# A block-recurrent ViT layer: query products moved to GpSimd, plane sums moved to VectorE

## The diff under test

GpSimd now forms state times query (`query_product`), with the query copied by ScalarE from PSUM to SBUF and scaled on the way (`take_query`). GpSimd's two folds are gone: VectorE reduces all eight planes in one reduction for each half (`read_out`). The state has two buffers in turns, the sum is written into the next one and tanh works in place, so tanh no longer waits for the query product. The gate is kept in SBUF in place of PSUM. The engines' lists are reordered: the query projection goes to the end of the turn before, `take_retrieved(n + 1, 0)` goes ahead of `squash(n, 1)`, `gate` moves a turn earlier and to a later place in it, the weight products are done in six blocks and two, and none of them ahead of the turn.

```diff
--- before.py
+++ after.py
@@ -49,7 +49,7 @@
 ROOT_TURNS = {2: 1, 5: 2}
 NORM_TURNS = {2: 2, 5: 3, 9: 4}
 FOLD_TURN = 2
-FOLD_CUTS = (2, 4, 6)
+FOLD_CUT = 6
 LAST_TURN = STEPS + 4
 
 
@@ -122,13 +122,13 @@
         norm = sb("norm", [P, STEPS, BLOCKS])
         nrecip = sb("nrecip", [P, STEPS, BLOCKS])
 
-        state = sb("state", [P, HALVES, HALF])
-        total = sb("total", [P, HALVES, HALF])
+        state = sb("state", [P, 2, HALVES, HALF])
         ret_prod = sb("ret_prod", [P, HALVES, HALF])
         out_prod = sb("out_prod", [P, HALVES, HALF])
         deltaT = sb("deltaT", [P, HALVES, P])
-        out_half = sb("out_half", [P, HALVES, HALF // 2])
+        qry = sb("qry", [P, 2, DIM])
         read_sum = sb("read_sum", [P, 2, DIM])
+        gate_s = sb("gate_s", [P, 2, DIM])
 
         h2 = sb("h2", [P, STEPS, DIM])
         sum2 = sb("sum2", [P, STEPS])
@@ -177,7 +177,7 @@
         ret_done, retT_ready, dT_out, del_ready = sem("ret_done"), sem("retT_ready"), sem("dT_out"), sem("del_ready")
         outer_done, sum_done, state_new = sem("outer_done"), sem("sum_done"), sem("state_new")
         qry_ready, outp_done = sem("qry_ready"), sem("outp_done")
-        folded_once, folded_twice, read_ready = sem("folded_once"), sem("folded_twice"), sem("read_ready")
+        qry_taken, read_ready = sem("qry_taken"), sem("read_ready")
         silu_ready, gated_ready = sem("silu_ready"), sem("gated_ready")
         h2_ready, nmean2_ok, stat2_ok, ve2_ok = sem("h2_ready"), sem("nmean2_ok"), sem("stat2_ok"), sem("ve2_ok")
         rstd2_ok, shift2_ok = sem("rstd2_ok"), sem("shift2_ok")
@@ -302,19 +302,20 @@
                 if n > 1:
                     gp.wait_ge(retT_ready, two(n - 2, h))
                 tt(ret_prod[:, h].rearrange("p (c i) -> p c i", i=BLK),
-                   state[:, h].rearrange("p (c i) -> p c i", i=BLK),
+                   state[:, (n - 1) % 2, h].rearrange("p (c i) -> p c i", i=BLK),
                    key[:, n, h * HKEY:(h + 1) * HKEY].unsqueeze(2).broadcast_to([P, HKEY, BLK]),
                    ALU.mult).then_inc(ret_done, 1)
 
-            def fold_read(n, h):
-
-                gp.wait_ge(outp_done, two(n, h))
+            def query_product(n, h):
+
+                gp.wait_ge(state_new, two(n, h))
+                gp.wait_ge(qry_taken, n + 1)
                 if n > 0:
-                    gp.wait_ge(read_ready, n)
-                a = out_half[:, h]
-                tt(a, out_prod[:, h, 0:HALF // 2], out_prod[:, h, HALF // 2:HALF], ALU.add).then_inc(folded_once, 1)
-                gp.wait_ge(folded_once, two(n, h))
-                tt(a[:, 0:HALF // 4], a[:, 0:HALF // 4], a[:, HALF // 4:HALF // 2], ALU.add).then_inc(folded_twice, 1)
+                    gp.wait_ge(read_ready, two(n - 1, h))
+                tt(out_prod[:, h].rearrange("p (c i) -> p c i", i=BLK),
+                   state[:, n % 2, h].rearrange("p (c i) -> p c i", i=BLK),
+                   qry[:, n % 2, h * HKEY:(h + 1) * HKEY].unsqueeze(2).broadcast_to([P, HKEY, BLK]),
+                   ALU.mult).then_inc(outp_done, 1)
 
             def layer_norm2(m):
                 gp.wait_ge(ve2_ok, m + 1)
@@ -326,26 +327,26 @@
             unit_key(0)
             unit_key(1)
             for n in range(LAST_TURN + 1):
+                if has(n - 1):
+                    query_product(n - 1, 1)
+                if has(n - 3):
+                    layer_norm2(n - 3)
+                if n in WEIGHT_TURNS:
+                    weights(WEIGHT_TURNS[n])
                 if has(n + 1):
                     retrieve(n + 1, 0)
-                if has(n - 1):
-                    fold_read(n - 1, 1)
-                if n in WEIGHT_TURNS:
-                    weights(WEIGHT_TURNS[n])
                 if n in ROOT_TURNS:
                     gains(ROOT_TURNS[n])
                 if n > 0 and n in EXP_TURNS:
                     exponential(EXP_TURNS[n])
+                if has(n):
+                    query_product(n, 0)
                 if n not in (0, 2) and has(n + 2):
                     unit_key(n + 2)
                 if has(n + 1):
                     retrieve(n + 1, 1)
                 if n in (0, 2):
                     unit_key(n + 2)
-                if has(n - 2):
-                    layer_norm2(n - 2)
-                if has(n):
-                    fold_read(n, 0)
                 if n == 0:
                     exponential(EXP_TURNS[n])
 
@@ -412,7 +413,6 @@
                     pe.wait_ge(e_ready, CHUNKS)
                 if pair == 7:
                     pe.wait_ge(key_ready, 6)
-                    pe.wait_ge(h2_ready, 1)
                 for i in range(PAIR):
                     s = pair * PAIR + i
                     pe.wait_ge(xt_in[s // CHUNK], 16)
@@ -454,7 +454,8 @@
                 if n == 0:
                     pe.wait_ge(proj_ready, 3)
                 else:
-                    pe.wait_ge(outp_done, two(n - 1, 1))
+                    pe.wait_ge(qry_taken, n)
+                    pe.wait_ge(xt_in[n // CHUNK], 16)
                 project(qry_b[:, 0:DIM], "q", n).then_inc(qry_ready, 1)
 
             def turn_normal(m):
@@ -470,9 +471,7 @@
                 g = m // PER_GROUP
                 pe.wait_ge(xn2T_ready, m + 1)
                 pe.wait_ge(wc_ready, KT * (g + 1))
-                if m + 3 < STEPS:
-                    pe.wait_ge(h2_ready, m + 4)
-                else:
+                if m > 0:
                     pe.wait_ge(y_done, m)
                 for k in range(KT):
                     mm(mix_b[:, 0:DIM], xn2T[:, m % RING, k * P:(k + 1) * P], wc[:, g % WC_RING, k, :], start=(k == 0), stop=False,
@@ -515,31 +514,27 @@
             score(1)
             keys(2)
             for n in range(LAST_TURN + 1):
-                u, before = fold_in(n), fold_in(n - 1)
+                before = fold_in(n - 1)
                 if 0 < n < STEPS:
                     retrieved(n, 1)
                     value(n, 1)
                     delta(n, 1)
                 if before is not None:
-                    fold(before, FOLD_CUTS[0] if before > 0 else 0, FOLD_CUTS[1])
+                    fold(before, 0, FOLD_CUT)
                 if 0 < n < CHUNKS - 1:
                     score(n + 1)
                 for pair in KEYS_MID.get(n, []):
                     keys(pair)
-                if has(n):
-                    query(n)
-                if has(n + 1):
-                    value(n + 1, 0)
-                if before is not None:
-                    fold(before, FOLD_CUTS[1], FOLD_CUTS[2])
+                if n == 0:
+                    query(0)
                 if 0 < n < CHUNKS - 1:
                     energies(n + 1)
                 if has(n + 1):
                     retrieved(n + 1, 0)
+                    value(n + 1, 0)
+                    delta(n + 1, 0)
                 if before is not None:
-                    fold(before, FOLD_CUTS[2], OT)
-                if has(n + 1):
-                    delta(n + 1, 0)
+                    fold(before, FOLD_CUT, OT)
                 if has(n - 5):
                     feed_forward(n - 5)
                 if before is not None:
@@ -548,10 +543,10 @@
                     energies(1)
                 if has(n - 3):
                     turn_normal(n - 3)
+                if has(n + 1):
+                    query(n + 1)
                 for pair in KEYS_END.get(n, []):
                     keys(pair)
-                if u is not None and u > 0:
-                    fold(u, 0, FOLD_CUTS[0])
 
 
         @block.scalar
@@ -615,19 +610,21 @@
                     act.wait_ge(outer_done, two(0, h))
                 else:
                     act.wait_ge(sum_done, two(n - 1, h))
-                    act.wait_ge(outp_done, two(n - 1, h))
-                fn(state[:, h], upd[:] if n == 0 else total[:, h], ACT.Tanh).then_inc(state_new, 1)
+                mine = state[:, n % 2, h]
+                fn(mine, upd[:] if n == 0 else mine, ACT.Tanh).then_inc(state_new, 1)
+
+            def take_query(n):
+                act.wait_ge(qry_ready, n + 1)
+                act.wait_ge(gain_ok, batch_of(n) + 1)
+                if n > 1:
+                    act.wait_ge(outp_done, two(n - 2, 1))
+                fn(qry[:, n % 2], qry_b[:, 0:DIM], ACT.Copy, scale=gain[:, n:n + 1]).then_inc(qry_taken, 1)
 
             def gate(m):
-                act.wait_ge(read_ready, m + 1)
-                if m >= 4:
-                    act.wait_ge(y_done, m - 3)
-                elif m >= 1:
-                    act.wait_ge(key_ready, STEPS // PAIR)
-                    act.wait_ge(h2_ready, m)
-                else:
-                    act.wait_ge(key_ready, 6)
-                fn(mix_b[:, DIM:2 * DIM], read_sum[:, m % 2], ACT.Silu).then_inc(silu_ready, 1)
+                act.wait_ge(read_ready, two(m, 1))
+                if m >= 2:
+                    act.wait_ge(h2_ready, m - 1)
+                fn(gate_s[:, m % 2], read_sum[:, m % 2], ACT.Silu).then_inc(silu_ready, 1)
 
```

(55 more changed lines are left out.)

## The computation

```python
# 1. token weighting: a softmax over an axis of length 1
h = (x * softmax(tanh(x @ W1 + b1) @ W2 + b2, axis=1)[..., None]).sum(axis=1)
# 2. recurrence over the 16 steps, for each lane 32 blocks of an 8x8 state S
k, v, q = layernorm(h) @ W_k.T, layernorm(h) @ W_v.T, layernorm(h) @ W_q.T
def step(S, k, v, q):
    k_norm = k / (norm(k, axis=-1) + 1e-6)
    retrieved = einsum('bnij,bnj->bni', S, k_norm)
    S_new = tanh(S + einsum('bni,bnj->bnij', v - retrieved, k_norm))
    Sq = einsum('bnij,bnj->bni', S_new, q)
    return S_new, Sq * silu(Sq)
h = h + out
# 3. eight linear pairs, one for each two steps, with no nonlinearity between them
h = h + ((layernorm(h) @ W1g.T + b1g) @ W2g.T + b2g)
```

## Baseline

| what | before |
|---|---|
| measured time, median of 3 runs | 217.21 us (217.19 to 219.18) |
| profiled execution, span of the slowest core | 216.5 us (cores 209.3 to 216.5) |
| TensorE busy | 183.5 us (85%) |
| VectorE busy | 172.4 us (80%) |
| GpSimd busy | 148.8 us (69%) |
| ScalarE busy | 118.1 us (55%) |
| chain that ended last, by engine | GpSimd 40%, TensorE 21%, issue 17%, VectorE 8%, ScalarE 8% |
| steady stretch 165 to 175 us, busy of 10 us | TensorE 9.54, VectorE 9.34, GpSimd 9.24, ScalarE 6.04 |

### Its profile

One profiled execution on the slowest core, in us unless ns is written; L12 is line 12 of the kernel. 1 busy time (PEld: TensorE's weight loads), 2 busy tenths in 40 slices (PEclk: granted clock), 3 DMA queues, 4 the chain that ended last, 5 costly groups with the idle time before them and its releaser, 6 DMA issues.

```text
span 216.5 us, 3191 instructions; the slowest of 8 cores (209.3 to 216.5 us)
## 1 busy us (share of the span) xinstructions
PE 183.5 (85%) x1002; PEld 149.4 (69%) x1002; DVE 172.4 (80%) x247; ACT 118.1 (55%) x284; POOL 148.8 (69%) x156
## 2 busy tenths in 40 slices
PE   0499789797977988688999998699999999969994
PEld 0268577676865967567888786578887877857772
DVE  2264897979879999999989889989899898982301
ACT  2125755468474659745646553546465564655640
POOL 1004299895589998697989898659898989718110
PEclk9999999998799999999999999799999999999999
DMA  6799999400000054003900660029005600000002
GB/s 171 188 259 336 331 319 344 167 3 2 3 0 0 0 210 182 0 0 93 345 5 0 214 223 3 0 73 351 16 2 198 241 29 0 24 22 2 26 25 73
DMA packets 7440, 24.23 MB, mean 112 GB/s; under 512 B 1280, under 2 KB 3456, under 8 KB 5376
## 3 DMA queue, kind: packets, MB, share of 16 engines
q1 hardware_dynamic: 7136, 23.64, 32.6%
q10 hardware_dynamic: 288, 0.39, 0.7%
HBM read 21.93 MB, written 2.10 MB: 111 GB/s over the span
## 4 chain that ended last, share of the span: by engine, by line
POOL 40%; PE 21%; issue 17%; DVE 8%; ACT 8%; DMA 4%; POOLq 0%; SPq 0%; ACTq 0%; DVEq 0%
POOL ret_prod L304 19%; POOL out_half L315 11%; PE fold_b L494 5%; DMA xt<-x_cols 4%; POOL key L294 3%; PE fold_b L381 3%; DVE upd L793 3%; PE mix_b L478 3%; POOL rstd L321 3%; PE mix_b L394 2%; POOL out_half L317 2%; PE rec_b L358 2%; ACT L597 2%; DVE out_prod L810 2%; PE fold_b L388 2%
## 5 line engine op out<-in xcount | busy, mean ns | idle before, releaser
L494 PE MATMUL fold_b<-w1g,w2g 128*128 128x257 f32 x256 | 66.4, 389 | 5.2 <-ACT wc L675 5.2
L304 POOL TENSOR_TENSOR ret_prod<-state,key 128x1024 f32<-128x1024 f32 x30 | 59.0, 1968 | 4.4 <-ACT state L619 4.3
L494 PEld LDWEIGHTS fold_b<-w1g,w2g 128*128 128x128 f32 x256 | 45.8, 195 | 12.6 <-issue 8.3
L793 DVE SCALAR_TENSOR_TENSOR upd<-del,gain_sq,key 128x1024 f32<-128x1024 f32 x32 | 41.0, 1280 | 4.4 <-PE del L358 4.0
L619 ACT ACTIVATE state<-total 128x1024 f32<-128x1024 f32 x30 | 31.7, 1055 | 17.7 <-DVE total L803 17.7
L315 POOL TENSOR_TENSOR out_half<-out_prod 128x512 f32<-128x512 f32 x32 | 40.8, 1276 | 0.0
L810 DVE SCALAR_TENSOR_TENSOR out_prod<-state,gain,qry_b 128x1024 f32<-128x1024 f32 x32 | 40.6, 1268 | 0.3
L803 DVE TENSOR_TENSOR total<-state,upd 128x1024 f32<-128x1024 f32 x30 | 36.6, 1220 | 1.0
L358 PE MATMUL rec_b<-ident,ret_prod 128*128 128x128 f32 x240 | 32.2, 277 | 3.1 <-POOL ret_prod L304 2.4
L358 PEld LDWEIGHTS rec_b<-ident,ret_prod 128*128 128x128 f32 x240 | 27.5, 143 | 9.4 <-POOL ret_prod L304 7.6
L321 POOL TENSOR_TENSOR rstd<-ve,mhalf 128x1 f32<-128x1 f32 x16 | 8.8, 549 | 25.8 <-ACT ve L642 25.8
(11 more groups left out here) (86 smaller groups left out, 254.9 us busy)
## 6 DMA issues: line engine op xcount, KB each, us to landing
w1g<-ffn_w SPq DMA_DIRECT2D x8, 1028.0 KB, 6.4
w2g<-ffn_w SPq DMA_DIRECT2D x8, 1024.0 KB, 8.8
xt<-x_cols SPq DMA_DIRECT2D x4, 512.0 KB, 12.4
x<-x_rows SPq DMA_DIRECT2D x4, 512.0 KB, 11.0
out<-h SPq DMA_DIRECT2D x16, 128.0 KB, 4.0
wk_rows<-w_k SPq DMA_DIRECT2D x1, 256.0 KB, 3.2
wv_rows<-w_v ACTq DMA_DIRECT2D x1, 256.0 KB, 4.3
wq_rows<-w_q SPq DMA_DIRECT2D x1, 256.0 KB, 9.5
```

The source lines that it names most:

```text
L304: tt(ret_prod[:, h].rearrange("p (c i) -> p c i", i=BLK), state[:, h].rearrange("p (c i) -> p c i", i=BLK), key[:, n, h * HKEY:(h + 1) * H ...
L494: last = mm(fold_b[:, 0:DIM + 1], w2g[:, g % RING, o, h * P:(h + 1) * P], w1g[:, g % RING, o, :], start=(o == 0), stop=(o == OT - 1), skip ...
L793: stt(upd[:].rearrange("p (j c) -> p j c", j=BLK).rearrange("p j (n i) -> p j n i", i=BLK), del_b[h][:, 0:P].rearrange("p (n i) -> p n i", ...
```

## On the chip

New time over old: 1.1432, so slower.

The changed kernel takes 249.22 us (247.15 to 249.97) against 217.2 us (217.14 to 219.18) for the one before: 1.1432 times as long, 95% interval 1.1378 to 1.1485. The prediction was 213.1 us with 208.5 to 217.8; it had the wrong sign. In some executions the cores of one die run slower with any kernel, so the ratios and the times of the experiments leave such executions out; without the one among these four the median is 249.06 us.

What follows compares the result with a forecast made beforehand. The prediction took a loop through GpSimd, TensorE and ScalarE to set the turn: GpSimd's 9.1 us plus about 0.35 us handover, 9.45 us. Saving 12 x 0.34 = 4.1 us from 217.2 gave 213.1 us, range 208.5 to 217.8.

Steps and rivals of the forecast that it cites:

- VectorE gains 0.5 to 0.75 us of slack: VectorE, each turn: loses two 1268 ns products and a 693 ns reduction, gains two 1024-element reductions of about 1.24 us each.
- GpSimd's balance, no relief: GpSimd, each turn: loses folds of 4.01 us, gains two products of 3.94 us; relief only about 0.07 us.
- The order shortens the turn to 9.45 us: Steady turn: reordering removes TensorE's idle 0.35 us; GpSimd's 9.1 us plus about 0.35 us handover replaces 9.79 us.
- Some 12 full turns, start and tail left as they are: Whole kernel: 0.34 us saved in each of some 12 turns, 4.1 us in all, nothing changed at either end.
- The strongest way to the other side: ScalarE's first-half copy ahead of second-half tanh delays GpSimd's second retrieval, 0.3 us over 13 turns: 221 us; slower by over 1%: 0.14.

## Looking back

### Why the prediction was wrong

**The main cause.** The change made VectorE the engine that sets the turn, 12.09 us in place of 9.78. Two things add up on it in every turn: two reductions over eight planes that lie 128 elements apart, 1.93 us each where 1.24 were assumed, and two waits of 1.2 us each in the gating and the residual, which now meet GpSimd's products. The reduction is the one whose cure wins back most. With the planes written side by side, and nothing else changed, it takes 1.21 us, the turn 9.29 us, and the kernel 218.7 us in place of 249.2. It costs twice: by its own length, and by where it puts the instructions behind it.

**The wait that it leads into: taking it away alone wins back 17 to 21 of the 32 us.** The gating and the residual had one input in PSUM and now have two in SBUF. In the changed kernel they took 1.63 and 1.66 us in a steady turn and ended 0.28 us behind GpSimd's product; with GpSimd idle at the end they took 0.40 and 0.47 us. They meet the product because a 1.93 us reduction starts together with a 1.06 us tanh, and the tanh releases the product. With the gate put back in PSUM, and the two instructions moved to stand together, the kernel took 227.9 us, and the gating took 0.42 us in the middle of a product; with the gate left in SBUF and the two instructions put ahead of the reductions, 228.6 to 232.3 us. The buffer alone, moved in the kernel before, cost 3.5 us, since there the two meet only short folds of 1.28 and 0.73 us. So it takes both, two SBUF inputs and that moment.

The Trainium skill, "SBUF — State Buffer", section "SBUF: two separate sides", says that VectorE with two SBUF inputs and a GpSimd instruction that reads SBUF lock each other out for whole instructions, whichever starts first. The trace agrees: 1.66 us against 0.47. It works the other way too: GpSimd's query product took 2.15 us where it began while VectorE held on, and 1.98 us with the gate in PSUM.

**"VectorE gains 0.5 to 0.75 us of slack" a turn: the step that failed, in two terms.** VectorE lost slack instead and took 12.09 us a turn. The first term is mis-sized: a reduction over 1024 elements was scaled from the one over 512 that took 693 ns. That one adds two planes. The trace of before also had one that adds eight values with a stride of 16 elements, over 512 elements, at 1019 ns (the key's squares), and twice that less a little is what was measured. Two reductions at 1.93 us in place of 1.24 are 1.38 us a turn. The second term was left out: the diff moves the gate from PSUM to SBUF, and nothing was charged for it; it is 1.21 + 1.18 = 2.4 us a turn. Taken together, VectorE's 9.15 us before (9.34 busy of 10, times 9.79), less 2.54 and 0.69 for what goes, plus 3.86 for the reductions and 2.4 for the waits, are 12.2, and 12.09 was measured. Without the waits the sum is 9.8, and with the gate in PSUM VectorE's own turn was 9.86 us, no shorter than the 9.78 of before: with these reductions no slack could be gained.

The Trainium skill, "Vector Engine (DVE) Microarchitecture Reference", section "Measured stream behaviour on trn2", says that an SBUF read runs at full rate only over runs of two or more adjacent words, and gives 1.73 ns an element for a source that hops at each element, and the full rate for one source that alternates between two regions. From 512 to 1024 elements that hop, over 16 and over 128 elements, this case shows (1.93 - 1.02) / 512 = 1.78 ns an element. From the two-plane reduction of 512 to the one of 1024 side by side it shows (1.21 - 0.69) / 512 = 1.02 ns. The traces agree: the reductions that hop at each element are slow, the two others are not.

**GpSimd's balance, no relief: nearly right.** It lost 4.01 us of folds a turn and gained two products, 3.94 us by assumption. In a steady turn of the changed kernel they took 4.30, since each began while VectorE held on, and 3.96 with the gate in PSUM.

**"The order shortens the turn to 9.45 us": borne out once VectorE is relieved, and by more than was said.** With the planes side by side the plain turn was 9.29 us, and with the gate in PSUM as well 9.28, 0.5 us under the 9.78 of before. TensorE's idle time in a turn, which the prediction wanted to remove, fell from 0.46 to 0.04 us there (busy for 9.32 of 9.78 us and for 9.24 of 9.28). In the changed kernel VectorE hid it. What the order alone did, apart from the second state buffer and the moved work, no run separates.

**"Some 12 full turns, start and tail left as they are": wrong.** Even with the gate in PSUM and the planes side by side the kernel took 220.8 us, not 213. Of the ten turns from step 5 to step 15 only five are plain, and they save 5 x 0.5 = 2.5 us. All ten together took 105.81 us against 105.64 before, since turns in which the key norms are scaled take more: those instructions went from a mean of 453 to 951 ns, 7.7 us in all. Another 2.8 us came ahead of step 5, and 1.2 us were saved behind step 15's first product. Why the small instructions grew was not tried; that GpSimd, now with fewer pauses, holds them up is only argued from the traces. In the changed kernel itself 4.7 us came behind step 15's first product.

**The strongest way to the other side that the prediction saw was wrong as well.** It was that ScalarE's copy, now ahead of the tanh, holds GpSimd back by 0.3 us a turn, at 221 us. With the planes side by side that order stays, and the plain turn is 9.29 us.

### What to carry to other kernels

Cost a reduction by its innermost access: take the row of one that walks with a stride and adds the same number of values, not just one with the same operation, and let the engine that writes the tile pay for the layout if it can (with the gate in PSUM, the layout made GpSimd's product 0.11 us longer and VectorE's reduction 0.73 us shorter).

When a diff moves an operand of a VectorE instruction from PSUM to SBUF beside a busy GpSimd, that instruction can take as long as the GpSimd instruction that it meets; ask which one that is, and place it where GpSimd waits. The cures of two costs on one engine do not add up in the time: here each of two edits alone won back 21 and 30 of 32 us, and both together 28. TensorE was then busy for 9.24 of 9.28 us of a turn, which is the likely reason, though no run tests it.

### What the runs showed of the hardware that was not expected

- GpSimd's write with a stride of 32 bytes cost little: with the gate in PSUM the query product took 1973 ns with the planes apart and 2087 ns with them side by side. With the gate in SBUF it was 2087 and 2097 ns, but there the first holds delays by VectorE: in the changed kernel's steady turn it is 2.15 us, against 1.98 us with the gate in PSUM.
- TensorE's clock was lower behind a long idle stretch. With the planes side by side, after an idle time of 4.36 us ahead of the transposes, they took 1.97 us in place of 1.09, and the granted clock from 100 to 103 us was 0.50, the lower of the two levels, 1.2 GHz. Windows of that kernel (stretch and length, busy time of each engine with its count, granted clock, DMA share, GB/s):

```profile
97.00:100.00 3.00, 0.19 (x1) 0.19 (x2) 2.96 (x5) 1.71 (x4) 2.36 (x2) 0.81 0.00 0
100.00:103.00 3.00, 3.00 (x14) 2.97 (x14) 2.80 (x5) 1.19 (x2) 2.39 (x2) 0.50 0.00 0
```

The mean clock of the changed kernel was 0.95 on both dies, against 0.98 to 0.99 before; it isn't needed to explain 12.09 us, since the changed kernel's turns of that length have a granted clock of 1.00.
